# A float32 attention block on one core: second-pass scores in float32r pairs, splits on GpSimd, first heads among the last projections

**Profiler page.** One profiled execution on the slowest core, in us unless ns is written; L12 is line 12 of the kernel. 1 busy time (PEld: TensorE's weight loads), 2 busy tenths in 40 slices (PEclk: granted clock), 3 DMA queues, 4 the chain that ended last, 5 costly groups with the idle time before them and its releaser, 6 DMA issues. The chain is left out here.

```text
span 3028.0 us, 67792 instructions
## 1 busy us (share of the span) xinstructions
PE 2907.8 (96%) x26944; PEld 1032.1 (34%) x26944; DVE 2759.8 (91%) x2836; ACT 2460.2 (81%) x4552; POOL 222.4 (7%) x392
## 2 busy tenths in 40 slices
PE   9947999999999999999999999999999999998897
PEld 5622333333333333333333333333333333324665
DVE  7838999999999999999999999999999999984776
ACT  4422999999999999999999999999999999996443
POOL 3000000000000000000000000000000000003443
PEclk9976999999999999999999999999999999999999
DMA  7644222222222222222222222222222222224441
GB/s 243 249 167 148 69 77 80 80 79 80 78 79 77 77 81 81 81 81 80 81 79 79 80 80 75 78 78 79 79 79 78 80 79 79 78 75 140 130 125 57
DMA packets 144181, 285.69 MB, mean 94 GB/s; under 512 B 26096, under 2 KB 65904, under 8 KB 143760
## 3 DMA queue, kind: packets, MB, share of 16 engines
q1 hardware_dynamic: 143888, 281.60, 30.1%
HBM read 213.10 MB, written 69.21 MB: 93 GB/s over the span
## 5 line engine op out<-in xcount | busy, mean ns | idle before, releaser
L674 DVE TENSOR_REDUCE b_chunk_max<-pair 128x1 f32<-128x1024 f32 x2048 | 2412.8, 1220 | 116.8 <-PE pair L511 94.5
L641 ACT ACTIVATE b_probs<-pair 128x512 f32<-128x512 f32 x4096 | 2216.5, 598 | 225.3 <-PE pair L541 31.9
L564 PE MATMUL pair<-b_probs,b_v 128*32 128x512 f32 x8192 | 1058.7, 592 | 0.2 <-ACT b_probs L641 0.2
L511 PE MATMUL pair<-b_k,b_q 54*128 54x512 bf16 x4096 | 792.7, 384 | 63.3 <-DVEq L678 45.7
L541 PE MATMUL pair<-b_q,b_k 105*32 105x512 bf16 x8192 | 809.4, 385 | 6.7 <-issue 0.8
L511 PEld LDWEIGHTS pair<-b_k,b_q 54*128 54x128 bf16 x4096 | 196.9, 93 | 821.6 <-issue 635.0
L541 PEld LDWEIGHTS pair<-b_q,b_k 105*32 105x32 bf16 x8192 | 213.5, 93 | 755.2 <-ACT b_probs L641 710.9
L551 PE MATMUL pair<-b_qa,b_ka 51*128 51x512 bf16 x2048 | 390.7, 378 | 4.1 <-ACT b_probs L641 3.8
L554 PE MATMUL pair<-b_qb,b_kb 54*128 54x512 bf16 x2048 | 389.4, 377 | 0.0
L564 PEld LDWEIGHTS pair<-b_probs,b_v 128*32 128x32 f32 x8192 | 253.8, 110 | 87.9 <-ACT b_probs L641 1.3
L695 POOL TENSOR_TENSOR b_neg_parts<-b_neg_max,b_zeros 128x16 bf16<-128x16 f32 x64 | 14.2, 222 | 2390.8 <-DVE b_neg_max L666 2390.8
(11 more groups left out here) (70 smaller groups left out, 1104.2 us busy)
## 6 DMA issues: line engine op xcount, KB each, us to landing
b_ka<-k_parts SPq DMA_DIRECT2D x128, 204.0 KB
b_k<-k_parts SPq DMA_DIRECT2D x192, 128.0 KB
v_rows<-a_v SPq DMA_DIRECT2D x4, 4096.0 KB, 19.6
b_q<-q_parts SPq DMA_DIRECT2D x128, 128.0 KB
b_kb<-k_parts SPq DMA_DIRECT2D x128, 128.0 KB
b_v<-v_rows SPq DMA_DIRECT2D x64, 256.0 KB
out_raw<-b_out SPq DMA_DIRECT2D x64, 256.0 KB, 2.0
b_k<-k_parts SPq DMA_DIRECT2D x64, 204.0 KB
```

What stands on the lines that cost most here:

```text
L511: last = nc.tensor.matmul(scores1[c % 2][:, i * N:(i + 1) * N], q1[par][a:a + R1, t * P:(t + 1) * P], k1[par][a:a + R1, keys + i * N:keys ...
L564: last = nc.tensor.matmul(out_ps[32 * j:32 * j + VW, :], v2[par][:, t, :], probs[:, t % PR, j * N:(j + 1) * N], start=(t == 0), stop=(t == ...
L641: nc.scalar.activation(probs[:, t % PR, j * N:(j + 1) * N], scores2[(b + par) % XB][:, :], ACT.Exp).then_inc(exp_done, 1)
L674: nc.vector.tensor_reduce(chunk_max[par][:, c:c + 1], scores1[c % 2][:, :], AX.X, ALU.max).then_inc(chunk_read, 1)
```

**Timings so far.**

- Time, median of 3: 3030.14 us
- Profiled execution: its own time, and its span: 3029.8 us, 3028.0 us
- Busy: PE, DVE, ACT, POOL: 2907.8, 2759.8, 2460.2, 222.4 us
- Busy in 400 to 1400 us: PE, DVE, ACT: 997.13, 975.58, 912.46 us
- PE busy, projections of q, k and v, and transposes of x: 55.7, 55.6, 62.3 and 16.8 us
- Granted PE clock, 200 to 250 and 250 to 300 us: 0.60, 0.64
- Store of one batch of values (4096 KB), issue to landing: 19.6 us

**Reference program.**

```python
Q, K, V = (x @ Wq + bq), (x @ Wk + bk), (x @ Wv + bv)      # each as [B, S, 16, 16]
scores = einsum('bqhd,bkhd->bhqk', Q, K) * 16 ** -0.5
scores = scores + slopes[h] * (k_position - q_position)     # alibi bias
attn = softmax(scores, axis=-1)
a = einsum('bhqk,bkhd->bqhd', attn, V).reshape(B, S, D) @ Wo + bo
x = layernorm(x + a)
ffn = gelu(x @ U1 @ V1 + b1) @ U2 @ V2 + b2                 # rank 64, width 1024
out = layernorm(x + ffn)
```

**Patch.** The splits move out of the projections: q and k are stored whole in float32. Later, for each head, they are loaded again, split on GpSimd into two bf16 parts (first pass) and two float32r parts (second pass), and stored. A second-pass block is one float32r product on 54 rows; two blocks sit on row groups 0 and 64. TensorE's order in a step becomes: values of two steps ago (eight products of 256 columns), chunk, pair of blocks, chunk, pair of blocks. The turned maximum takes a slot of the three banks of the blocks. The first phase has four banks instead of eight, ScalarE copies half of the transposed x, and the first pass of head 0 and a part of that of head 1 stand among the projections of the last batch.

```diff
-R1 = 3 * HD + 2 * PARTS
-R2 = 6 * HD + 3 * PARTS
+R1 = 3 * HD + 6
+R2 = 3 * HD + 6
...
-                    for g in range(0, P, Q):
-                        last = nc.tensor.matmul(bank(par, b)[g:g + Q, :], k2[par][0:R2, t * P + g:t * P + g + Q],
-                                                q2[par][0:R2, j * N:(j + 1) * N], start=True, stop=True)
-                    last.then_inc(block_made, 1)
...
+                    nc.tensor.matmul(scores2[slot % XB], exact(k2[par][a:a + R2, t * P:(t + 1) * P]),
+                                     exact(q2[par][a:a + R2, j // 2 * N:(j // 2 + 1) * N]),
+                                     start=True, stop=True).then_inc(block_made, 1)
...
+                def step(head, t):
...
+                    for half in range(2):
+                        if of >= 0:
+                            values(of, value_step, half)
+                    if t * NB == TURN_AT and head < BH - 1:
+                        turn_max(head + 1)
+                    for half in range(2):
+                        beyond, c = divmod(2 * t + FIRST + half, CH)
+                        if head + 1 + beyond < BH:
+                            pass1_chunk(head + 1 + beyond, c)
+                        block_of(head, t, 2 * half)
+                        block_of(head, t, 2 * half + 1)
...
+                for b in range(B):
+                    first_phase["transpose_x"](pe, b)
+                    for i in range(QK):
+                        first_phase["project_tile"](pe, b, i)
+                        if b == B - 1:
+                            pass1_chunk(0, 2 * i)
+                            pass1_chunk(0, 2 * i + 1)
+                    for i in range(VG):
+                        first_phase["project_values"](pe, b, i)
+                        if b == B - 1 and i < FIRST // 2:
+                            pass1_chunk(1, 2 * i)
+                            pass1_chunk(1, 2 * i + 1)
...
+                def split_rows(head):
...
+                    nc.gpsimd.tensor_tensor(coarse_sb[:, :, 0, :], whole, clear, ALU.add).then_inc(high_made, 1)
+                    nc.gpsimd.tensor_tensor(exact(fine_sb[:, :, 0, :]), whole, clear, ALU.add).then_inc(high_made, 1)
+                    pool.wait_ge(high_made, 2 * head + 1)
+                    nc.gpsimd.tensor_tensor(coarse_sb[:, :, 1, :], whole, coarse_sb[:, :, 0, :], ALU.subtract).then_inc(parts_made, 1)
+                    pool.wait_ge(high_made, 2 * head + 2)
+                    nc.gpsimd.tensor_tensor(exact(fine_sb[:, :, 1, :]), whole, fine_sb[:, :, 0, :], ALU.subtract).then_inc(parts_made, 1)
...
+                def during(head):
+
+                    if head + 2 < BH:
+                        load_pass1(head + 2)
+                    if head + 1 < BH:
+                        load_pass2(head + 1)
+                    if head > 0:
+                        store_out(head - 1)
+                    if head + 4 < BH:
+                        load_rows(head + 4)
+                    if head + 3 < BH:
+                        store_parts(head + 3)
+                    if head + 1 < BH:
+                        load_max(head + 1)
...
+                for b in range(2, B):
+                    first_phase["store_rows"](sp, b)
+                    first_phase["store_values"](sp, b)
+                load_max(0)
+                during(0)
```

More of the change, by code:

```diff
@@ L8 @@
 F32 = mybir.dt.float32
+F32R = mybir.dt.float32r
 BF16 = mybir.dt.bfloat16
@@ L27, with exact, bfloat16_parts @@
 SCALE = float(HD) ** -0.5
-PARTS = 3
-SPLIT_ROWS = PARTS * HD + PARTS
 VW = 2 * HD
-def split_constant(x):
+CUT = S * HD // P
+def exact(ap):
+    return ap.bitcast(F32R)
+def bfloat16_parts(x):
     parts, rest = [], x.astype(np.float32)
-    for _ in range(PARTS):
+    for _ in range(3):
         part = rest.astype(mybir.dt.np(BF16))
@@ L40, in split_constant, with float32r_parts @@
     return np.stack(parts, axis=-2)
+def float32r_parts(x):
+    bits = x.astype(np.float32).view(np.uint32)
+    kept = (bits + np.uint32(0x7FF) + ((bits >> np.uint32(12)) & np.uint32(1))) & np.uint32(0xFFFFF000)
+    high = kept.view(np.float32)
+    return np.stack([high, x - high], axis=-2)
 def alibi_rows():
@@ L46, in alibi_rows, with projections @@
     ramp = slopes[:, None] * np.arange(S, dtype=np.float32)[None, :]
-    return split_constant(ramp), split_constant(-ramp)
+    return {"alibi_k_coarse": bfloat16_parts(ramp), "alibi_q_coarse": bfloat16_parts(-ramp),
+            "alibi_k_fine": float32r_parts(ramp), "alibi_q_fine": float32r_parts(-ramp)}
 HALVES = [(n, c) for n in range(2) for c in range(KC)]
[L54 to L63, removed]
+XG = KC * NB
+QK = 2 * KC * NB
+VG = NT // 2
+SLOTS = XG + QK + VG
+RING = 4
+def projections(nc, outer, pairs, x, weights, biases, rows, v_rows, identity_in, x_room):
     names = ("q", "k")
-    parts_stored, v_stored, alibi_stored = stores_done
     with ExitStack() as ctx:
@@ L82, in project_and_split @@
         xT = sb("xT", [P, KC, S])
-        full = sb("full", [P, 2, N])
-        rest = sb("rest", [P, 2, N])
-        parts = {n: sb("parts_" + n, [P, KC, PARTS, S], BF16) for n in names}
+        full = [sb(f"full{i}", [P, S]) for i in range(len(HALVES))]
         v_sb = sb("v", [P, H, NT, VW])
-        banks = [pairs[i // 2][:, i % 2 * N:(i % 2 + 1) * N] for i in range(8)]
+        banks = [pairs[2 + i // 2][:, i % 2 * N:(i % 2 + 1) * N] for i in range(RING)]
         constants_in = sem("constants_in")
@@ L124, in last_value_tile @@
[L124 to L144, removed]
@@ L160, in project_and_split @@
[L160 to L167, removed]
+        transposed = sem("transposed")
+        xT_ready = [sem(f"xT_ready{c}") for c in range(KC)]
+        projected = sem("projected")
@@ L196, in _ @@
[L196 to L211, removed]
-                    pe.wait_ge(x_in[j], b * 16 + 16)
[L213 to L220, removed]
-                pe.wait_ge(constants_in, 16 * 6)
[L222 to L239, removed]
-                    last = value_tile(banks[t // 2 % 8], t)
-                    if t % 2:
-                        last.then_inc(v_projected, 1)
-            transpose_and_project(B - 1)
-            pe.wait_ge(part1_out, B * QK)
-            for t in range(NT // 2):
-                last_value_tile(pe, t)
@@ L249, in _, with load_next_x, store_rows @@
-        @block.scalar
-        def _(act):
-            for half_stored in parts_stored:
-                act.sem_inc(half_stored, 16)
+        def load_next_x(sp, b):
+            sp.wait_ge(transposed, b * XG)
+            load_x(sp, b)
+        def store_rows(sp, b):
+            for i, (n, c) in enumerate(HALVES):
+                sp.wait_ge(full_ready, b * QK + (i + 1) * NB)
+                sp.dma_start(rows[b * H + c * HH:b * H + (c + 1) * HH, n, :, :], full[i][:, :]).then_inc(rows_stored[i], 16)
@@ new lines, in store_values, with rows_of, values_of @@
+        def store_values(sp, b):
+            sp.wait_ge(v_ready, (b + 1) * VG)
+            sp.wait_ge(ones_set, 1)
+            sp.dma_start(v_rows[b * H:(b + 1) * H, :, :].rearrange("h p n -> p h n"),
+                         v_sb[:, :, :, :].rearrange("p h t w -> p h (t w)")).then_inc(v_stored, 16)
+        def rows_of(sp, head):
+            for i, (n, c) in enumerate(HALVES):
+                if c == head % H // HH:
+                    sp.wait_ge(rows_stored[i], 16 * (head // H + 1))
+        def values_of(sp, head):
+            sp.wait_ge(v_stored, 16 * (head // H + 1))
@@ new lines, in stored_of, with free_bank @@
+        def stored_of(sp, b):
+            for half_stored in rows_stored:
+                sp.wait_ge(half_stored, 16 * (b + 1))
+            sp.wait_ge(v_stored, 16 * (b + 1))
+        def free_bank(pe, slot):
+            if slot >= RING:
+                b, r = divmod(slot - RING, SLOTS)
+                if r < XG:
+                    pe.wait_ge(xT_ready[r % KC], b * NB + r // KC + 1)
+                elif r < XG + QK:
+                    pe.wait_ge(full_ready, b * QK + r - XG + 1)
+                else:
+                    pe.wait_ge(v_ready, b * VG + r - XG - QK + 1)
+            return banks[slot % RING]
@@ new lines, in transpose_x @@
+        def transpose_x(pe, b):
+            if b == 0:
+                pe.wait_ge(ident_in, 16)
+            for g in range(XG):
+                j, c = divmod(g, KC)
+                if c == 0:
+                    pe.wait_ge(x_in[j], b * 16 + 16)
+                bank = free_bank(pe, b * SLOTS + g)
+                for i in range(NB):
+                    last = nc.tensor.transpose(bank[:, i * P:(i + 1) * P], x_sb[:, j * 4 + i, c * P:(c + 1) * P], ident[:, :])
+                last.then_inc(transposed, 1)
@@ new lines, in project_tile @@
+        def project_tile(pe, b, i):
+            n, c, j = tiles[i]
+            if b == i == 0:
+                pe.wait_ge(constants_in, 16 * 6)
+            if n == c == 0:
+                for ready in xT_ready:
```

(240 more changed lines are left out.)

439 lines of the change are left out of this document (132 added, 307 removed).

**Estimate beforehand.** The prediction took VectorE's maximum reductions to set the pace of the attention. From 3030 us it took 22 us for the turned maximum and 38 us for the start, giving 2970 us, range 2930 to 3060.

**After the run.** New time over old: 1.1222, so slower.

The changed kernel takes 3402.55 us (median of 4 runs, 3397.42 to 3409.82) against 3030.49 us before: ratio 1.1222, 95% interval 1.1192 to 1.1252. It is 12% slower.

The account below looks back on a forecast made before the run.

Parts of the forecast that it names:

- VectorE keeps the pace: Attention steps, 400 to 2700 us: VectorE's reductions still set the step, as TensorE's streams fall from 2.19 to 1.75 us.
- slower way: Attention step: float32r pair takes twice 0.22 us or more, step grows about 0.1 us, near 3080 us; chance of slower 0.18.
- A float32r pair costs about a bf16 pair: Second pass on TensorE: two float32r pairs replace four bf16 groups, each pair at about a bf16 pair's cost.
- 22 us back from the turned maximum: Each head: turned maximum leaves the banks VectorE reads, returning 0.35 of 0.59 us waited, x 64 = 22 us.
- 38 us at the start: Before the attention: first exponential at about 245 us instead of 282.7, as splits leave ScalarE and VectorE; 38 us earlier.
- The tail after the last exponential: End of the kernel, after the last head: claimed unchanged by the change.

**Why the prediction was wrong.**

**The main cause.** After the change a step of the attention is a closed loop of waits of 2.80 us, where VectorE alone would need 2.37 us. Blocks have three PSUM banks, so the second block of a step's second pair needs the bank of the first block of its first pair. It waits for that exponential, and behind it in TensorE's order stand the whole value product (1.00 us), a chunk and the next pair, on whose first block ScalarE waits next. With the value product split in two parts, one ahead of each chunk and pair, and the same products streamed, the kernel took 3014.5 us in place of 3402.6 us (the turned maximum and the copy of a head's output moved behind the first part with it). That 388 us is more than the whole loss of 372 us. The kernel before had three banks and a value product in one piece as well, and its step took 2.38 us. What made the loop longer is taken apart below.

**VectorE keeps the pace: failed.** The prediction said that the step stays VectorE's because TensorE's streams fall from 2.19 to 1.75 us. It added streams and did not follow the loop through the banks. The streams were themselves put too low: the 2.19 us count a block and the chunk behind it as 0.44 us, where the trace of the kernel before has 0.54 us (1503.38 to 1503.92). Its own slower way did see it ("a pair, the value product and a chunk separate exponentials by more than three banks hold"), but tied it to slow float32r products and priced it at 0.1 us a step, for which it gave no working. The loop needs no slow product: with constant bf16 operands in the second pass the step was still 2.67 us and the kernel 3267 us. The loss was 0.39 us a step on average (2.806 against 2.419 us), 396 us in all.

**What the loop holds.** From start to start: lone fourth block to values 0.43 us, values to chunk 1.00, chunk to pair 0.04, pair to exponential 0.68, exponential to the next lone block 0.65. By the records of before one could have summed a group's spacing 0.22, values 0.87, a chunk 0.22, a group's duration 0.38 and an exponential 0.60: 2.29 us, only 0.08 us under VectorE's 2.37. The other 0.51 us are the lone block (0.43, not 0.22), the values (1.00, not 0.87), the way from the chunk to the exponential (0.72, not 0.60) and from there to the fourth block (0.65, not 0.60). In the kernel before, the fourth block was 0.22 us ahead of the values, the first block stood directly behind them, and the step was 2.38 us:

```profile
1502.29 0.40 PE L541 MATMUL pair<-b_q,b_k 105*32 105x512 bf16 x4
...
1503.70 0.39 PE L511 MATMUL pair<-b_k,b_q 54*128 54x512 bf16 x2
...
1504.67 0.40 PE L541 MATMUL pair<-b_q,b_k 105*32 105x512 bf16 x4
```

Some 0.2 of the 0.51 us are turns of TensorE between two layouts. In the kernel before, the whole blocks and the values both used groups of 32 weight columns, and a block was followed by the values after 0.22 us, by a chunk, which has the other layout, after 0.32 us (1503.38 to 1503.70). After the change the blocks have the layout of the chunks, so there is a turn on both sides of the values, inside the loop: the chunk starts 0.31 us after the last of the values, where the values themselves start 0.22 us apart. With constant bf16 operands in the second pass the lone block took 0.31 us to the values, 0.09 us above the 0.22 of before; the other 0.12 us of its 0.43 came with float32r.

Each length was tested. Exponentials on half the columns, 0.22 us shorter, made the step 0.21 us shorter (3181 us). The constant bf16 second pass, with the lone block 0.12 us shorter, made it 0.13 us shorter (3267 us). The first block directly behind the values, with 0.13 us less to its exponential, made it 0.12 us shorter (3295 us). That the turns cost what they do was read from the rows and not tested by a run of its own.

**A float32r pair costs about a bf16 pair: right for the stream.** Chunk and pair together take 0.46 us with float32r and 0.44 us with bf16. It was wrong for a block alone: 0.43 us to the values against 0.31. Its weight load takes 0.18 us against 0.09, and no product runs meanwhile, which is a likely reason and was not tested.

**22 us back from the turned maximum: failed.** The prediction took back 0.35 of the 0.59 us that VectorE waited in each head. In the changed kernel the loop hides this. With the value product split, where VectorE does set the pace again, it waits 44.8 us for TensorE in 52 heads, 0.86 us a head, and the average step is 2.433 us against 2.419 us before. One head's waits, first in the kernel before, behind the turned maximum, then in the kernel with the split value product (its L493 is a chunk, L532 the values, L591 the copy of the output), behind the turned maximum and behind the copy:

```profile
549.28 2.36 DVE L674 TENSOR_REDUCE b_chunk_max<-pair 128x1 f32<-128x1024 f32 x2 [0.39 <-PE pair L511]
```

```profile
527.73 2.58 DVE L637 TENSOR_REDUCE b_chunk_max<-pair 128x1 f32<-128x1024 f32 x2 [0.21 <-PE pair L493]
...
536.91 0.64 PE L532 MATMUL pair<-b_probs,b_v 128*32 128x256 f32 x8 [0.56 <-ACT b_out L591]
...
537.91 1.22 DVE L637 TENSOR_REDUCE b_chunk_max<-pair 128x1 f32<-128x1024 f32 x1 [0.63 <-PE pair L493]
```

At the turned maximum nothing came back: 0.39 us before, and now 0.21 us ahead of the first reduction and 0.22 us more on the two reductions together (2.58 us in place of 2.36). It lies in another bank now, but TensorE still takes it in order ahead of a chunk, which is a likely reason and was not tested. The rest of the wait is at another place, which the prediction does not have: the value product waits 0.56 us for ScalarE's copy of a head's output, the chunk stands behind it, and VectorE waits 0.63 us. In the kernel before, VectorE waited only some 0.2 us a head away from the turned maximum (0.59 less 0.39).

**38 us at the start: right in kind, 30 us measured.** The prediction had the first exponential at about 245 us: projections until 225 us, then 20 us behind the last store of values. It starts at 252.5 in place of 282.7 us. The projections ended some 12 us later than estimated (237 us), and the wait behind the store was 14 us in place of 20. The trace of the changed kernel shows the store's issue, then the four loads of maximum rows behind it, then TensorE's first pair after 14 us of idling:

```profile
237.12 0.37 SPq L140 DMA_DIRECT2D v_rows<-a_v  x1
237.54 7.79 SPq L416 DMA_DIRECT2D b_q<-b_neg_rows  x4
```

```profile
251.60 0.80 PE L520 MATMUL pair<-b_q,b_k 54*128 54x512 f32 x2 [14.06 <-issue]
```

That the store delays those loads is read from this order and was not tested. The tail after the last exponential was forecast unchanged and nearly is: 268.0 and 269.9 us.

**What to carry to other kernels.**

Before reordering an engine that is fed through a few buffers, write down for each buffer the loop "made, read, made again" with everything that stands in order between, in durations until the result is there and not in streaming spacings, and compare it with the bound of the busiest engine. A long piece of independent work (here 1.00 us of values) belongs between two refills in parts, not ahead of one in a piece. TensorE was busy 90% of the time here (899.8 of 1000 us, from 400 to 1400 us) and idled for ScalarE in every step: such a share isn't a rate limit; halving the other engine's work is a quick test of it. When products change their layout on the array, add the turns to the loop.

**What the runs showed of the hardware.**

A float32r product of 54 rows, 128 weights and 512 columns has records of 0.57 to 0.58 us behind a chunk and 0.50 us alone, against 0.38 to 0.39 us in bf16. Its weight load takes 193 ns in the mean, a bf16 chunk's 93 ns. The Trainium skill, "TensorE: Matmul & The Clock Gate", section "Weight-path perf modes — Fast Weight Load (FWL) and DoubleRow", says that the fast weight load is on for 128 weights of a type other than FP32. The two load times agree with it if float32r counts as FP32 there; no run varied this alone.

Going over from the values (32 weight columns in each of four groups) to a chunk (row groups of 54 rows) takes 0.31 us from the last product's start to the next start (the last of 16 records starts 0.69 us after the first, 1.07 less 0.38, and the chunk after 1.00 us), where two products of the same kind follow one another in 0.22 us. The Trainium skill, "TensorEngine Tiling (Array Packing)", section "Key Properties", says "Mode switching requires drain". The trace agrees that a turn costs time, about 0.1 us each; what the array does meanwhile no row shows.

GpSimd is busy 481.5 us in place of 222.4, mostly with splits of 1.17 to 1.28 us each, and VectorE's reductions out of PSUM kept their 1220 ns: the splits did not slow them here.
